# A second wait ahead of each group of row gathers in a graph-attention kernel

## The chip, the cores and the metric

The kernel runs on one core of a Trainium2 chip. The metric is the device time of one execution in microseconds (us). Before the change the median of three runs is 1049.22 us (1046.39 to 1049.32). A further execution was taken with the hardware profiler on; its numbers are used throughout.

## The reference

One layer of graph attention over 6250 nodes and 100000 edges, with a residual connection and a layer norm. The edges are sorted by their destination `dst`; the sources `src` are random.

```python
Q_h = (x @ Wq + bq).reshape(N, H, D)          # N 6250, H 8 heads, D 12
K_h = (x @ Wk + bk).reshape(N, H, D)
V_h = (x @ Wv + bv).reshape(N, H, D)
E = (edge_attr @ We + be).reshape(-1, H, D)   # 100000 edges
score = K_h[src_idx] * Q_h[dst_idx] / sqrt(D) * E
score = exp(clip(score.sum(-1, keepdims=True), -5.0, 5.0))
wV = segment_sum(V_h[src_idx] * score, dst_idx)
Z = segment_sum(score, dst_idx)
h_out = wV / (Z + 1e-06)
x = layernorm(x + h_out)
```

## The kernel before

The edges are cut into 99 groups: 96 of 1024 edges (8 tiles of 128), then three short ones of 8, 4 and 2 tiles. (In the code a group's number is `at` or `g`.) A starting phase comes first. TensorE multiplies all node rows by the weights; the products K and V go to a table `kv_table` in HBM, Q goes to `q_table`. Then the main loop takes group after group, with work on all engines:

- **GpSimd (POOL)** issues the gathers. One gather is one indirect DMA that fetches the K and V rows of 128 edges by their source index (L378). A group of 8 tiles takes 8 gathers, and all groups are issued one after the other, in order. The destination is `kv[:, k]`, a ring of 8 slots (`U = 8`, k is the group modulo 8). The first four groups are different: for them POOL gathers plain rows of x (`xg`, L376) while the table isn't yet there, and TensorE makes K and V of them (L508, L522). Groups 4 to 7 are the first that are gathered from the table, once it is written (`kv_out`). Group 8 and later ones use a slot a second time, so before the first gather of group `at` POOL waits until VectorE has formed the messages of group `at - 8` (`msg_done`, L366).
- **TensorE (PE)** has three kinds of work in each turn of the loop (`products`). In turn g it first transposes the queries times edge terms of group g+1 (`to_rows`, L452, needs `qe_done`). Then it makes the edge term and the query rows of group g+2 (`to_edges`, L435 and L441); after the last L441 of a group the semaphore `q_done` goes up by one. Then it waits for `msg_done` of group g and adds that group's messages into the sums (L497). At every fourth group it also turns a finished block of sums (L462) ahead of that.
- **VectorE (DVE)** does, in turn g (`arithmetic`): the product with the gathered keys (`qke`, L867, needs the gathers of group g), the query times edge product of the next group (`qe`, L787), the sum over a head (L876), the clip (L882), the placement matrix of the next group (L775), the messages (`msg`, L891), and the selection matrix of group g+3 (`pick`, L766; the profile shows this tile as `q_parts`, whose memory it uses). Steps of the layer norm of a finished block lie between.
- **ScalarE (ACT)** copies the edge term out of PSUM (L602) and takes the exponential (L616).
- **SyncE (SP)** issues the other loads. In turn g it waits for `q_done` to reach g+1 (L321) and then loads the query windows, the edge attributes and the relative indices of later groups (L231, L220, L215).

Nothing is reordered by a planner: each engine runs its own list in the written order, and semaphores alone hold the lists together. A second form of the pass (`first` is False) is compiled but is only run for inputs whose edges are not in the expected order.

Of the kernel before, what the change touches and what calls it, by code (L numbers as in the profile page):

```python
# [19 lines left out]
EPS_Z = 1e-6  # L20
EPS_LN = 1e-5
U = 8
TURNS = NB // U
XG = 4
KV_CHUNKS = (4, 6, 10, 10, 8, 6, 4, 2)
# [27 lines left out]
def lap(r, k, ring):  # L53

    return (U // ring) * r + k // ring + 1


def gnn_program(nc, xT, ones, xrows, src, dst_group, dst_tile, eaT, w_node, w_edge, out):
# [10 lines left out]
    with ctx:  # L69
        def sb(name, shape, dt):  # L70
            return ctx.enter_context(nc.sbuf_tensor(name, shape, dt))
# [6 lines left out]
        def sem(name):  # L78
            sems.append(ctx.enter_context(nc.semaphore(name)))
            return sems[-1]  # L80
# [5 lines left out]

        kv = sb("kv", [P, U, T, 2 * D], f32)
        kv_stage = kv[:].rearrange("p s t f -> p (s t) f")[:, 0:NR // P]
# [76 lines left out]
        turned, turned_up, conv_mm, conv_up = sem("turned"), sem("turned_up"), sem("conv_mm"), sem("conv_up")  # L165
        kv_in = [sem(f"kv_in{i}") for i in range(U)]
        ea_in = [sem(f"ea_in{i}") for i in range(EAR)]
# [8 lines left out]
        e_done, q_done, sum_done = sem("e_done"), sem("q_done"), sem("sum_done")  # L176
# [14 lines left out]
        def tiles(at):  # L191

            return TAIL_TILES[at - NB] if at >= NB else T

        def engine_turns(eng, body, unrolled):
# [3 lines left out]
            if unrolled:  # L199
                for at in range(NG + 1):  # L200
                    body(at // U, at % U, at)
                return
            for at in range(2 * U):
                body(at // U, at % U, at)
            with eng.Fori(2, TURNS - 1) as r:
                for k in range(U):
# [4 lines left out]
        def edge_pass(first):  # L211
# [23 lines left out]
            with nc.Block() as block:  # L235
# [119 lines left out]
                @block.gpsimd  # L355
                def _(pool):
                    if first:
                        nc.gpsimd.iota(node_id[:], pattern=[[0, 1]], base=0, channel_multiplier=1,
                                       allow_small_or_imprecise_dtypes=True).then_inc(ids_made, 1)
                        nc.gpsimd.iota(node_row[:], pattern=[[1, P]], base=0, channel_multiplier=0,  # L360
                                       allow_small_or_imprecise_dtypes=True).then_inc(ids_made, 1)

                    def gathers(at):

                        if at >= U:
                            pool.wait_ge(msg_done, at - U + 1)  # L366
                        if first and at == 0:
                            pool.wait_ge(idx_in, 16)
                        if first and at == XG:
                            pool.wait_ge(idx_rest_in, 16)  # L370
                            pool.wait_ge(kv_out, 16 * len(KV_CHUNKS))
                        k = at % U
                        for t in range(tiles(at)):
                            sources = bass.IndirectOffsetOnAxis(ap=idx[:, at * T + t:at * T + t + 1], axis=0)
                            if first and at < XG:
                                pool.indirect_dma_start(xg[:, k, t], None, xrows, sources).then_inc(xg_in[k], 16)  # L376
                            else:
                                pool.indirect_dma_start(kv[:, k, t], None, kv_table, sources  # L378
                                                        ).then_inc(kv_in[k], 16)

                    for at in range(NG):
                        gathers(at)
                    for s in range(U):
                        groups = len(range(s, NG, U)) - (1 if first and s < XG else 0)
                        missing = (T - TAIL_TILES[s]) if s < len(TAIL_TILES) else 0
                        pool.wait_ge(kv_in[s], 16 * (T * groups - missing))
                    if first:
                        for s in range(XG):
                            pool.wait_ge(xg_in[s], 16 * T)
                    nc.gpsimd.dma_reset()  # L390
# [630 lines left out]
```

## Time and profile before

| What | us |
|---|---|
| median of three runs | 1049.22 |
| profiled execution | 1042.78 |
| its span, first to last instruction | 1040.8 |
| POOL busy in the span | 767.4 |
| PE busy | 664.1 |
| DVE busy | 615.9 |
| ACT busy | 181.3 |

The profiled execution is 1.98 us longer than its span, and 6.4 us shorter than the median of the runs. In the busy time of POOL the gap of 0.30 us between two gathers isn't counted, so an engine that issues gathers without a stop shows up at about three quarters. All starts are counted from the first instruction.

### The profile page before, as it was taken

To read this page: it belongs to the slowest core of one execution; us is meant where nothing else is said; L and a number is where in the kernel's file an instruction comes from. 1 tells how busy PE (TensorE), PEld (TensorE's weight loads), DVE (VectorE), ACT (ScalarE), POOL (GpSimd) and SP (SyncE) were. 2 spreads that over 40 slices of the span, in tenths; PEclk is the share of its full clock that TensorE was granted. 3 is DMA by queue.
4 is the path that set the end of the run, shared out by engine and by line. 5 is a ranking of instruction groups with operands and counts; after the bars stand their busy time and mean duration, and the time that the engine had idled before them with its cause. 6 is when DMAs were issued, how large, how long until landed. Compare 5 with 4: busy or idle time off the path is not lost. (4 is left out here: it accounts for less than half of the span.)

```text
span 1040.8 us, 11935 instructions
## 1 busy us (share of the span) xinstructions
PE 664.1 (64%) x3376; PEld 442.5 (43%) x3376; DVE 615.9 (59%) x1205; ACT 181.3 (17%) x343; POOL 767.4 (74%) x788
## 2 busy tenths in 40 slices
PE   4998888655665466566655675765566556646663
PEld 4984555433343244334433443443334334433432
DVE  1434999655565466465556655664656456647554
ACT  2452222111111111111111111111111111111110
POOL 7673777777777777777777777777777777777772
PEclk9868999887788767767877887788778767876785
DMA  7787887656556646555665565465555654664531
GB/s 193 244 272 195 211 213 203 154 153 162 143 134 181 155 127 161 154 155 144 162 163 146 130 176 160 133 165 144 160 141 144 183 143 133 168 163 128 138 78 45
DMA packets 101083, 165.51 MB, mean 159 GB/s; under 512 B 45135, under 2 KB 63728, under 8 KB 101008
## 3 DMA queue, kind: packets, MB, share of 16 engines
q1 hardware_dynamic: 63987, 89.34, 31.4%
q0 software_dynamic: 37024, 75.35, 27.7%
q8 instruction: 28, 0.46, 0.2%
q14 instruction: 44, 0.36, 0.1%
HBM read 152.22 MB, written 12.39 MB: 158 GB/s over the span
## 5 line engine op out<-in xcount | busy, mean ns | idle before, releaser
L378 POOL DMA_INDIRECT kv<-kv_table,idx x750 | 736.1, 981 | 243.3 <-issue 226.4
L452 PE MATMUL psT<-identity,qe 96*128 96x96 f32 x782 | 114.1, 306 | 329.1 <-DVE qe L787 328.7
L867 DVE TENSOR_TENSOR qke<-psT,kv 128x768 f32<-128x768 f32 (+1 forms) x99 | 93.5, 945 | 340.2 <-DMA kv<-kv_table,idx 338.9
L435 PE MATMUL psE<-ea,we 97*96 97x512 f32 x392 | 259.0, 798 | 0.0
L452 PEld LDWEIGHTS psT<-identity,qe 96*128 96x128 f32 x782 | 91.9, 177 | 345.1 <-DVE qe L787 341.8
L497 PEld LDWEIGHTS psA<-place,msg 128*104 128x104 f32 x1564 | 165.3, 182 | 30.9 <-DVE msg L891 23.4
L497 PE MATMUL psA<-place,msg 128*104 128x104 f32 x1564 | 174.2, 267 | 3.6 <-DVE msg L891 0.8
L602 ACT ACTIVATE qe<-psE 96x1024 f32<-96x1024 f32 (+1 forms) x99 | 99.8, 1008 | 216.4 <-PE psE L435 216.3
L787 DVE TENSOR_TENSOR qe<-psQ,qe 96x1024 f32<-96x1024 f32 (+1 forms) x99 | 118.5, 1197 | 10.4 <-ACT qe L602 10.4
L616 ACT ACTIVATE msg<-clipped 128x64 f32<-128x64 f32 (+1 forms) x99 | 25.3, 256 | 550.7 <-DVE clipped L882 550.7
L435 PEld LDWEIGHTS psE<-ea,we 97*96 97x96 f32 x392 | 75.4, 217 | 78.3 <-issue 78.3
L775 DVE TENSOR_TENSOR place<-psI,rel_tile 128x832 f32<-128x832 f32 (+1 forms) x99 | 98.2, 992 | 0.8 <-PE psA L497 0.7
L891 DVE TENSOR_TENSOR msg<-kv,msg 128x768 f32<-128x768 f32 (+1 forms) x99 | 92.9, 939 | 0.1
L876 DVE TENSOR_REDUCE logit<-qke 128x64 f32<-128x768 f32 (+1 forms) x99 | 91.4, 923 | 0.0
L441 PE MATMUL psQ<-q_parts,qwin 126*96 126x512 bf16 x196 | 72.5, 457 | 0.3 <-DVE q_parts L766 0.3
L441 PEld LDWEIGHTS psQ<-q_parts,qwin 126*96 126x96 bf16 x196 | 30.3, 155 | 83.2 <-issue 83.1
L766 DVE TENSOR_SCALAR q_parts<-q_parts,query_id 126x1024 bf16<-126x1024 bf16 x99 | 47.8, 482 | 15.9 <-DMA q_parts<-rel_table 15.9
L376 POOL DMA_INDIRECT xg<-xrows,idx x32 | 30.7, 961 | 11.1 <-issue 9.5
L882 DVE TENSOR_SCALAR clipped<-logit 128x64 f32<-128x64 f32 (+1 forms) x99 | 21.6, 219 | 4.6
L405 PE MATMUL psE<-wn,xt 97*128 97x192 f32 x52 | 14.7, 429 | 14.6 <-DMA xt<-ones 12.3
L462 PE MATMUL psA<-identity,accT 104*128 104x104 f32 x73 | 14.7, 308 | 14.3 <-ACT accT L610 13.9
L839 DVE TENSOR_SCALAR ob<-yb,stat,spread 128x96 f32<-128x96 f32 x73 | 22.4, 363 | 0.0
(107 smaller groups left out, 332.3 us busy)
## 6 DMA issues: line engine op xcount, KB each, us to landing
ea<-eaT SPq DMA_DIRECT2D x99, 384.0 KB, 4.2
q_parts<-rel_table SPq DMA_DIRECT2D x99, 252.0 KB
kv<-kv_table,idx POOLq DMA_INDIRECT x750
qwin<-q_table SPq DMA_DIRECT2D x198, 23.6 KB
xb<-xrows SPq DMA_DIRECT2D x24, 144.0 KB, 4.2
out<-ob SPq DMA_DIRECT2D x24, 144.0 KB
q_table<-q_parts SPq DMA_DIRECT2D x4, 720.0 KB
kv_table<-kv SPq DMA_DIRECT2D x2, 960.0 KB, 7.1
```

The source lines that it names most:

```text
L378: pool.indirect_dma_start(kv[:, k, t], None, kv_table, sources).then_inc(kv_in[k], 16)
L435: last = nc.tensor.matmul(psE[0:D, h, 0:size], we[:], ea[:, k % EAR, edge:edge + size], start=True, stop=True)
L441: last = nc.tensor.matmul(psQ[0:D, h, 0:size], qwin[0:QR, k % QRING, h], pick[0:QR, k % 2, h * GE // 2:h * GE // 2 + size], start=True, st ...
L452: last = nc.tensor.transpose(psT[:, t % 2, t // 2 * D:(t // 2 + 1) * D], qe[0:D, k % 2, t * P:(t + 1) * P], identity[0:D, 0:D])
L497: last = nc.tensor.matmul(psA[0:ML, off:off + PW], msg[:, s, t], place[:, s, t], start=opens, stop=closes)
L602: nc.scalar.activation(qe[0:D, k % 2, 0:edges], psE[0:D].rearrange("d b e -> d (b e)")[:, 0:edges], ACT.Copy).then_inc(e_up, 1)
L766: nc.vector.tensor_scalar(pick[0:QR, k % 2], rel[0:QR, k % RELR], query_id[0:QR], None, ALU.is_equal).then_inc(pick_done, 1)
L775: nc.vector.tensor_tensor(place[:, k % 2, 0:nt], ps_ids[:, 0:PW].unsqueeze(1).broadcast_to([P, nt, PW]), rel_tile[:, bass.ds(g * T, nt)].u ...
L787: nc.vector.tensor_tensor(qe[0:D, k % 2, 0:edges], psQ[0:D].rearrange("d b e -> d (b e)")[:, 0:edges], qe[0:D, k % 2, 0:edges], ALU.mult). ...
L867: nc.vector.tensor_tensor(qke[:, 0:nt].rearrange("p (t b) d -> p b t d", **by_bank), psT[:, :, 0:nt // 2 * D].rearrange("p b (t d) -> p b ...
L876: nc.vector.tensor_reduce(logit[:, 0:nt * H], qke[:, 0:nt].rearrange("p t (h d) -> p (t h) d", h=H), AX.X, ALU.add).then_inc(logit_done, 1)
L891: nc.vector.tensor_tensor(msg[:, s, 0:nt, 0:D].rearrange("p t (h d) -> p t h d", h=H), kv[:, k, 0:nt, D:2 * D].rearrange("p t (h d) -> p t ...
```

## The change

A new constant `CLOSE`, equal to `U` (8), and a further wait of POOL. Before the first gather of each group `at` from 8 to 98, POOL now waits for `msg_done` as before and also for `q_done` to be at least `at - 1`. That is the point where TensorE has made the query rows of group `at - 2`. The new wait is only in the first form of the pass, the one that runs here.

```diff
@@ -20,6 +20,7 @@
 EPS_Z = 1e-6
 EPS_LN = 1e-5
 U = 8
+CLOSE = U
 TURNS = NB // U
 XG = 4
 KV_CHUNKS = (4, 6, 10, 10, 8, 6, 4, 2)
@@ -364,6 +365,8 @@
 
                         if at >= U:
                             pool.wait_ge(msg_done, at - U + 1)
+                        if first and at >= CLOSE:
+                            pool.wait_ge(q_done, at - 1)
                         if first and at == 0:
                             pool.wait_ge(idx_in, 16)
                         if first and at == XG:
```

No instruction of any engine changes its place. The lists of TensorE, VectorE, ScalarE and SyncE are the same row for row; in POOL's list 91 first gathers of a group wait for `q_done` and `msg_done` where they waited for `msg_done` alone.

## Rows read from the trace of the kernel before

**Rows 1.** The page, costliest group: count | busy us, mean ns | idle before.
```profile
L378 POOL DMA_INDIRECT kv<-kv_table,idx x750 | 736.1, 981 | 243.3 <-issue 226.4
```

**Rows 2.** Who waited for whom: engine line <- releaser: total us, times, longest us.
```profile
DVE qke L867 <- DMA kv<-kv_table,idx: 338.9, 76, 9.2
POOL kv L378 <- issue: 226.4, 743, 0.3
...
POOL kv L378 <- DVE msg L891: 14.3, 6, 12.8
```

**Rows 3.** The gathers of the table, L378: duration ns min/median/max, first and last start.
```profile
L378 POOL DMA_INDIRECT kv<-kv_table,idx x750: 942/946/1792, 45.6 to 1021.3; - x188
```

**Rows 4.** The chain that ended last: start, us, what.
```profile
1021.31 3.40 DMA kv<-kv_table,idx
...
1033.50 0.33 DVE ob L839
```

**Rows 5.** Timeline of POOL: start, duration, instruction, [idle before it <-releaser].
```profile
45.63 0.95 POOL L378 DMA_INDIRECT kv<-kv_table,idx  x1 [2.64 <-DMA kv_table<-kv]
...
85.42 0.95 POOL L378 DMA_INDIRECT kv<-kv_table,idx  x1 [0.30 <-issue]
99.17 0.94 POOL L378 DMA_INDIRECT kv<-kv_table,idx  x1 [12.80 <-DVE msg L891]
...
109.16 0.95 POOL L378 DMA_INDIRECT kv<-kv_table,idx  x1 [0.31 <-issue]
...
181.99 1.18 POOL L378 DMA_INDIRECT kv<-kv_table,idx  x1 [0.30 <-DVE msg L891]
```

**Rows 6.** Timeline of TensorE: ahead of the loop, then turns 4 and 5.
```profile
90.02 3.62 PE L435 MATMUL psE<-ea,we 97*96 97x512 f32 x4
...
118.19 0.59 PE L462 MATMUL psA<-identity,accT 104*128 104x104 f32 x3 [0.58 <-ACT accT L610]
...
119.28 1.88 PE L435 MATMUL psE<-ea,we 97*96 97x512 f32 x4
121.00 0.60 PE L441 MATMUL psQ<-q_parts,qwin 126*96 126x512 bf16 x2
...
127.44 0.60 PE L441 MATMUL psQ<-q_parts,qwin 126*96 126x512 bf16 x2
```

**Rows 7.** Timeline of SP, the loads that wait for the same value of q_done.
```profile
121.83 0.84 SPq L231 DMA_DIRECT2D qwin<-q_table  x2
```

**Rows 8.** Timeline of VectorE: messages of group 0, products of groups 1 and 2, keys of groups 8, 10 and 14.
```profile
97.95 0.95 DVE L891 TENSOR_TENSOR msg<-kv,msg 128x768 f32<-128x768 f32 x1
...
105.47 0.94 DVE L867 TENSOR_TENSOR qke<-psT,kv 128x768 f32<-128x768 f32 x1
106.33 1.21 DVE L787 TENSOR_TENSOR qe<-psQ,qe 96x1024 f32<-96x1024 f32 x1
...
140.04 0.95 DVE L867 TENSOR_TENSOR qke<-psT,kv 128x768 f32<-128x768 f32 x1
...
152.29 0.95 DVE L867 TENSOR_TENSOR qke<-psT,kv 128x768 f32<-128x768 f32 x1
...
176.68 0.96 DVE L867 TENSOR_TENSOR qke<-psT,kv 128x768 f32<-128x768 f32 x1 [0.41 <-DMA kv<-kv_table,idx]
```

**Rows 9.** First gather of group 60 on POOL, and the query rows of group 58 on TensorE.
```profile
635.21 0.95 POOL L378 DMA_INDIRECT kv<-kv_table,idx  x1 [0.30 <-issue]
...
614.65 1.06 PE L441 MATMUL psQ<-q_parts,qwin 126*96 126x512 bf16 x2
```

**Rows 10.** One long gather on POOL and the selection matrix made beside it on VectorE.
```profile
571.49 1.66 POOL L378 DMA_INDIRECT kv<-kv_table,idx  x1 [0.30 <-issue]
...
572.55 0.48 DVE L766 TENSOR_SCALAR q_parts<-q_parts,query_id 126x1024 bf16<-126x1024 bf16 x1
```

**Rows 11.** Stretches: busy us (x) of each engine, granted clock, DMA share, GB/s.
```profile
87.00:97.00 10.00, 6.50 (x23) 3.48 (x24) 4.74 (x6) 1.26 (x2) 0.00 (x0) 0.66 0.77 186
107.00:122.00 15.00, 13.04 (x80) 8.11 (x80) 14.77 (x23) 4.09 (x7) 11.34 (x13) 1.00 0.80 206
```

## The prediction, made before the changed kernel was run

> **What bounds the kernel now.** I read the costliest groups of the page first. The gathers of the table are 750 instructions of 0.981 us with a gap of about 0.30 us before each: 736.1 busy and 243.3 idle make 979.4 us of a span of 1040.8 [rows 1]. Then the table of waits: of POOL's idle time 226.4 us are 743 gaps of at most 0.3 us, in which it waited for nobody, and only one wait was long, 12.80 us for the first messages [rows 2, 5]. So from 99.17 us, the first gather of group 8, to the last gather at 1021.31 POOL issues without a stop. VectorE on the other hand waited for gathered rows 76 times, 338.9 us in all [rows 2]. The chain that ended last says the same: it goes back from the last layer-norm step at 1033.50 to the landing of the last gather and from there along POOL [rows 4]. The bound is therefore the issuing of gathers on POOL. TensorE and VectorE have room.
>
> Before 99.17 there is one hole. The gathers of groups 4 to 7 run from 45.63 to 86.37 (85.42 + 0.95). Group 8 needs the slot of group 0, and the messages of group 0 end at 98.90 (97.95 + 0.95); the gather starts 0.27 later [rows 5, 8]. Any time by which this hole gets longer is time in which the bounding engine stands still.
>
> **The change part by part.** It removes and moves nothing, and adds 91 waits, one at each group from 8 to 98. I split them into the first one, the later ones, and the price of a wait that is already met.
>
> *The wait at group 8.* It wants q_done at 7, the query rows of groups 0 to 6. By the code TensorE makes those of group 6 in turn 4 of the loop, after the messages of group 3 are summed; turn 4 is the first in which a block of sums is turned, and this L462 stands at 118.19 in the trace. So the L441 at 121.00 is group 6, and q_done is 7 at 121.60 (121.00 + 0.60) [rows 6]. SP waits for the very same value before its loads of turn 6, and it issues them at 121.83 [rows 7]. With the 0.27 that POOL takes to react, the first gather of group 8 starts at 121.87 in place of 99.17: **22.7 us later**. Can the work up to 121.6 come sooner when those gathers are gone? Turns 1 to 3 of VectorE have no wait worth the name and it needs none of the rows of group 8 there (it is at groups 1 to 4, whose rows landed or were made by then); without a row for a gain I take 0. POOL does nothing else in that time, so no work covers the 22.7.
>
> Does the end move by all of it? In the kernel before VectorE starts late and has a stock of gathered groups. It takes the keys of group 10 at 152.29, and first waits for a gather at 176.68, at group 14 [rows 8]. After that it is fed just in time to the end. A stock at the start doesn't help an engine that is fed just in time at the end, so the last landing moves by the full 22.7. Only the point where VectorE begins to starve comes sooner: from 109.16 to 99.17 a group takes POOL 10.0 us, so in the changed kernel the last gather of group 8 is issued about 130.7 and has landed before group 8 is wanted at 140.04, while the last of group 10 is issued about 151 and lands after 152.29 [rows 5, 8]. The wait moves, the sum doesn't.
>
> *The waits at groups 9 to 98.* Group 9 wants the query rows of group 7: done at 128.04 (127.44 + 0.60), against a gather that would start at 131.86 (109.16 + 22.7) [rows 5, 6]. Met, with 3.8 us to spare. For each later group q_done moves on by a turn of 5 to 7 us while VectorE catches up, and POOL by some 10 us, so the margin grows. In the steady part I take group 60: its first gather starts at 635.21, and the query rows of group 58 are done at 615.71, 19.5 us before [rows 9]. Both move together after the change. Price of a wait not yet met: 0.
>
> *A wait that is met.* POOL already carries one at each of these gathers, and the gap before it is 0.30 us as before a gather without one [rows 5]. Two waits at one instruction stand at VectorE's qe product (e_up and q_done): it starts at 106.33, before the instruction ahead of it has ended at 106.41, so no gap at all [rows 8]. By these rows the price is 0. The nearest bound above is another such gap of 0.30 us for each wait, 27 us for 91 (91 x 0.30), if POOL's sequencer took the second wait by itself and did not do it ahead; the bound below is 0. I take 0, since the pair on VectorE is the nearest row, and keep part of the 27 for the range.
>
> The Trainium skill has a figure for this: "Advanced Engine Details and Errata", section Network/Comms, gives 50 to 100 ns for a sequencer on trn2 to read a semaphore. An estimate from that page would be 91 times that, 4.6 to 9.1 us, if none of it were hidden; the sum would then be 27 to 32 us. The rows that have a wait and no longer gap speak against it.
>
> *Long gathers.* The usual gather takes 0.946 us, the mean is 0.981 [rows 1, 3]; over 750 the excess is 26.6 us (736.1 - 750 x 0.946). The one at 571.49 takes 1.66 and ends at 573.15; the selection matrix of a group on VectorE runs from 572.55 to 573.03 within it [rows 10]. If this is the cause, a selection matrix that is made while POOL stands still costs nothing. VectorE makes about one each turn, so some 95 of them share the 26.6 us, 0.28 each, and in the 22.7 us that POOL now waits there are four: 4 x 0.28 = 1.1 us less. I take this 1.1 off; its bounds are 0 and the 1.1 again (2.2), as layer-norm steps lie in that stretch too.
>
> "SBUF — State Buffer" of the Trainium skill, section "SBUF: two separate sides", says that while VectorE runs an instruction in a two-port mode GpSimd can't write its descriptors and so a gather stands still until that instruction ends. By that rule the row just read is such a block and agrees with it, ending 0.12 us after the selection matrix.
>
> Sum: 22.7 + 0 + 0 - 1.1 = 21.6 us. The profiled execution would go from 1042.78 to 1064.4 (its span from 1040.8 to 1062.4). The median of the runs lies 6.4 us above that execution, a difference that the trace doesn't explain and that should be there again: 1049.2 + 21.6 = **1070.8 us**.
>
> **The rivals.**
>
> *Each met wait costs POOL time.* Place: the 91 first gathers. At 0.10 us it is 9 us more (1080), at 0.30 us it is 27 us more (1098). For it: POOL has no slack anywhere, so every nanosecond counts, and its trace has no gather with two waits whose gap I can read cleanly. Against: the rows above. 7 in 100.
>
> *TensorE's clock rises later.* Ahead of the loop the edge term of a group takes 3.62 us, in turn 4 it takes 1.88 [rows 6]; the granted clock is 0.66 of the full 2.4 GHz over 87 to 97 us and 1.00 over 107 to 122 [rows 11], so the first stretch holds time at the lower level, 1.2 GHz. If an execution stayed at that level through turns 1 to 4, each would be 1.74 us longer by the edge term alone, q_done would be at 7 some 7 us later, and the time about 1078. For it: the hole now rests on TensorE, not on VectorE alone. Against: nothing that TensorE does before 121.6 is changed. 5 in 100.
>
> *The delay is absorbed.* If the stock of gathered rows covered the wait, the time would be 1049. For it: group 8 is used only at 140.04, 32 us after its last gather began in the kernel before. Against: that stock is used up at 176.68, and from then to the end VectorE waits for POOL [rows 2, 8]. 3 in 100. That the wait isn't in the way at all, since the value is reached in time, has the same time; the trace has it 22.4 us late at group 8.
>
> *Faster, since the long gathers go.* Place: all gathers. If with the waits the gathers fell between VectorE's instructions and the whole 26.6 us of excess went, the sum would be 22.7 - 26.6 = -3.9, 1045.3 us. It turns faster from the point where 25.8 us of the 26.6 are saved (22.7 + 0.3% of 1049). For it: the excess exists. Against: in the steady part the wait is met 19.5 us early and so moves no gather against VectorE. 1 in 100.
>
> **How the numbers follow.** The forecast has 84 in 100, with a range of its own of 1065 to 1076: the bounds of the long gathers, up to 0.05 us for each wait (4.6 us), and the spread of the runs of before. The range for 8 in 10 is 1064 to 1079; it takes in part of the first two rivals on the high side, and below it a base as low as the profiled execution. A measurement of this kernel tells a change from none beyond about 0.3%, 3 us. Slower by more than that are the forecast and the first two rivals, 96 in 100, of which I leave 1 to errors in my counting of groups: 95. Same: 3 and that one, 4. Faster: 1.
>
> **What would show it.** In the profile of the changed kernel the 33rd gather from the table starts at about 121.9 us, and the idle time before it is about 35.5 us (121.9 - 86.4), put down to TensorE's L441. All other gaps before gathers stay at 0.30, and the last gather starts at about 1043. VectorE's first wait for a gather is at group 10. Gaps above 0.30 at every eighth gather would show the first rival, an L441 of group 6 well after 121 the second. A last gather near 1021 after a start at 121.9 would make the prediction wrong in its main step, and so would further idle times of microseconds at later groups.

## The result

The changed kernel takes 1070.0 us (median of 9 runs, 1066.03 to 1072.23); the kernel before has 1046.39 (9 runs, 1041.91 to 1049.55). The ratio is 1.0223, with a 95% interval of 1.0198 to 1.0249: slower by 23.6 us. The profiled executions are 1068.38 and 1042.78 us.

The page of the changed kernel (costliest groups: count | busy us, mean ns | idle before):

```profile
span 1066.6 us, 12026 instructions
...
PE 666.2 (62%) x3376; PEld 444.5 (42%) x3376; DVE 616.5 (58%) x1205; ACT 181.5 (17%) x343; POOL 767.5 (72%) x788
...
L381 POOL DMA_INDIRECT kv<-kv_table,idx x750 | 736.4, 982 | 269.0 <-issue 227.3
```

The work is the same: the gathers are busy 736.4 us against 736.1 [rows 1]. Only the idle time before them grew, from 243.3 to 269.0, and that is 25.7 of the 25.8 us that the span got longer. There are 91 more instructions than the 11935 of before: one for each added wait.

The table of waits says where the idle time is (us in total, times, longest):

```profile
POOL kv L381 <- issue: 227.3, 746, 0.3
POOL kv L381 <- DVE msg L894: 38.1, 3, 37.5
...
DVE qke L870 <- DMA kv<-kv_table,idx: 360.7, 74, 9.5
```

The gaps of 0.3 are as before; one wait went from 12.8 to 37.5 us [rows 2]. VectorE waits 21.8 us longer for rows, since the rows now come later. The place, in the timelines of POOL, TensorE, SP and VectorE (start, duration, instruction, [idle before it]):

```profile
84.47 1.03 POOL L381 DMA_INDIRECT kv<-kv_table,idx  x1 [0.30 <-issue]
...
91.70 2.65 PE L438 MATMUL psE<-ea,we 97*96 97x512 f32 x4
...
98.12 3.62 PE L438 MATMUL psE<-ea,we 97*96 97x512 f32 x4
...
98.67 0.95 DVE L894 TENSOR_TENSOR msg<-kv,msg 128x768 f32<-128x768 f32 x1
...
122.86 0.60 PE L444 MATMUL psQ<-q_parts,qwin 126*96 126x512 bf16 x2
...
123.69 0.84 SPq L232 DMA_DIRECT2D qwin<-q_table  x2
124.21 0.94 POOL L381 DMA_INDIRECT kv<-kv_table,idx  x1 [37.46 <-DVE msg L894]
...
149.46 0.96 DVE L870 TENSOR_TENSOR qke<-psT,kv 128x768 f32<-128x768 f32 x1 [0.72 <-DMA kv<-kv_table,idx]
...
1047.29 0.97 POOL L381 DMA_INDIRECT kv<-kv_table,idx  x1 [0.30 <-issue]
```

The first gather of group 8 starts at 124.21 in place of 99.17, 25.0 us later, and the last gather at 1047.29 in place of 1021.31, 26.0 us later [rows 4, 5]. Between the two POOL issues 718 gathers in 924.1 us, 0.9 more than before. The 25.0 have three parts. The query rows of group 6 lie 22.43 us behind the old start in the trace of before (121.60 - 99.17). In this execution they come another 1.86 us later (123.46 against 121.60): TensorE's work ahead of the loop ends later (the edge term of group 1 starts at 91.70 against 90.02 [rows 6]), and its edge term in turn 0 takes 3.62 us against 3.06 in the trace of before:

```profile
96.79 3.06 PE L435 MATMUL psE<-ea,we 97*96 97x512 f32 x4
```

And POOL starts 0.75 after them.

Part of this is not the change. The messages of group 0, which no new wait touches, also end later in this execution: at 99.62 (98.67 + 0.95) against 98.90. So 0.7 of the 25.0 us is a later start of the whole loop, and the wait itself costs 24.3: the 23.8 us from the end of these messages to the query rows of group 6 (22.7 in the trace of before), and 0.48 of slower reaction. That distance of 22.7 differs from execution to execution: it is 22.4 in close14, 22.7 in only8, 22.9 in close12, 23.1 in single and 23.8 in close9. With the 0.48 the wait costs 22.9 to 24.3 us, and the 23.6 between the medians lie within that.

The profile puts the wait down to VectorE's messages, but those of group 0 were long done; the one that ended it is TensorE's L444. SP's start at 123.69, on the same value, points to that, and the run single shows it.

### The profile page after: what moved, and what is told of

It reads as the page before. It is cut to its first block and busy times, and to the rows that moved or that the text cites. A ratio compares the mean times of both kernels' runs of the same rounds, so it can differ in the third digit from the quotient of the medians.

```text
span 1066.6 us, 12026 instructions
## 1 busy us (share of the span) xinstructions
PE 666.2 (62%) x3376; PEld 444.5 (42%) x3376; DVE 616.5 (58%) x1205; ACT 181.5 (17%) x343; POOL 767.5 (72%) x788
## 3 DMA queue, kind: packets, MB, share of 16 engines
q0 software_dynamic: 37024, 75.35, 26.9%
## 5 line engine op out<-in xcount | busy, mean ns | idle before, releaser
L381 POOL DMA_INDIRECT kv<-kv_table,idx x750 | 736.4, 982 | 269.0 <-issue 227.3
L444 PE MATMUL psQ<-q_parts,qwin 126*96 126x512 bf16 x196 | 73.0, 460 | 1.0 <-DVE q_parts L769 1.0
L444 PEld LDWEIGHTS psQ<-q_parts,qwin 126*96 126x96 bf16 x196 | 30.5, 156 | 85.1 <-issue 85.1
L769 DVE TENSOR_SCALAR q_parts<-q_parts,query_id 126x1024 bf16<-126x1024 bf16 x99 | 47.7, 481 | 16.5 <-DMA q_parts<-rel_table 16.5
## 6 DMA issues: line engine op xcount, KB each, us to landing
qwin<-q_table SPq DMA_DIRECT2D x198, 23.6 KB
```

What stands on the lines that cost most here:

```text
L444: last = nc.tensor.matmul(psQ[0:D, h, 0:size], qwin[0:QR, k % QRING, h], pick[0:QR, k % 2, h * GE // 2:h * GE // 2 + size], start=True, st ...
L769: nc.vector.tensor_scalar(pick[0:QR, k % 2], rel[0:QR, k % RELR], query_id[0:QR], None, ALU.is_equal).then_inc(pick_done, 1)
```

## The experiments

Each ran beside the kernel before on the same chip. "Excess" is what the gathers into `kv` take over 0.946 us each: busy time of their group on the page, less the count times 0.946. It is 26.6 us before and 26.9 after (736.4 - 709.5).

**Which of the waits cost: four thresholds.** The edit is a number, or one comparison.

```diff
-CLOSE = U
+CLOSE = 14        # close14; 12 in close12, 9 in close9
```
```diff
-                        if first and at >= CLOSE:
+                        if first and at == CLOSE:        # only8
                             pool.wait_ge(q_done, at - 1)
```

> The new wait starts at group 14 in place of group 8; 85 of the 91 waits stay. One hole: in the trace of before the query rows of group 12 are done 3.7 us ahead of the first gather of group 14, so every wait is met, and the time is that of before (ratio 0.998 to 1.002); from the first gather of group 8 to the end of the last POOL takes 923 to 924 us and no gap before a gather is over 0.31 us. Rival, a met wait costs POOL time: with 0.05 us each it is 4 us over before, with 0.26 (all of the measured 23.6 us over 91 waits) 22 us over it, and the gaps ahead of a group's first gather are wider than the others.

Measured: ratio 0.999 (0.9965 to 1.0016). 85 waits that are met cost nothing that can be measured. From group 8 on, the mean gap before the first gather of a group and before any other is 0.305 us for both. POOL takes 925.8 us from the first gather of group 8 to the end of the last, where 923 to 924 were expected. The gaps are as expected; the 2.8 us more are in the gathers themselves, which are busy 738.9 us in this execution (736.1 before). Why these are longer no trace shows.

> The new wait starts at group 12. One hole: the query rows of group 10 are done at 145.5 us in the trace of before, its first gather of group 12 starts at 139.8, so POOL stands 5.7 us there plus some 0.5 us of reaction, once: 6 us over before (ratio 1.006). Rival, the stock of gathered rows absorbs the wait: 0. Rival, a met wait costs: the 22 us of the run with group 14 and 6 more.

Measured: ratio 1.0048 (1.0025 to 1.0070), 5.0 us on 1047.9. POOL has one more hole:

```profile
148.41 0.95 POOL L381 DMA_INDIRECT kv<-kv_table,idx  x1 [6.74 <-DVE msg L894]
```

It is 6.44 us longer than a gap of 0.30, where 6.2 were expected.

> The new wait starts at group 9, so group 8 is gathered as before. One hole: the query rows of group 7 are done at 128.0 against a gather at 109.2, 18.9 us and some 0.5 us of reaction: 19.4 us over before (ratio 1.0185), the hole is now between groups 8 and 9. Rival, absorbed by the stock, which is one group larger here: well below 19.

Measured: ratio 1.0158 (1.0126 to 1.0191), 16.5 us, a little under the 19.4 expected, with the interval reaching to 20.0. In its profile the old hole of 11.4 us ahead of group 8 is back, and one of 20.31 stands ahead of group 9. The stretch from the first gather of group 8 to the end of the last one is 20.1 us longer than before (943.4 us against 923.2), of which the new hole less a gap makes 20.0.

> The new wait at group 8 alone, the 90 others are gone. One hole: the same as the full change, 22 to 24 us over before (ratio 1.021 to 1.024), the first gather of group 8 at 121.9 to 124.3. Rival, met waits cost: faster than the full change by 90 times the price of one.

Measured: ratio 1.0216 (1.0177 to 1.0254), the loss of the full change with one of its 91 waits. The first gather of group 8 starts at 123.06. The four together say: the loss is the one hole at the first group that waits for `q_done`, by its length. No part of the stock of gathered rows or of the number of waits can be seen in it.

**The size of the reaction.** The wait for the messages is dropped where `q_done` stands in for it:

```diff
-                        if at >= U:
+                        if at >= U and not first:
                             pool.wait_ge(msg_done, at - U + 1)
```

> From group 8 on POOL waits for q_done alone; the wait for msg_done is left out, since q_done at this value comes after it by TensorE's order. One hole: 22 to 23 us over before, as with both waits. On the size: if the 0.75 us between the last query rows of group 6 and the first gather of group 8 (0.27 after msg_done in before) comes from two waits at one instruction, it is 0.27 here; if it is how long q_done takes to reach POOL, it stays 0.75.

Measured: ratio 1.0203 (1.0164 to 1.0242). TensorE's and POOL's timelines, and the table of waits:

```profile
122.54 0.60 PE L444 MATMUL psQ<-q_parts,qwin 126*96 126x512 bf16 x2
...
123.41 1.02 POOL L381 DMA_INDIRECT kv<-kv_table,idx  x1 [36.54 <-PE psQ L444]
...
POOL kv L381 <- PE psQ L444: 37.5, 4, 36.5
```

The gather starts 0.27 after the query rows (123.41 - 123.14), not 0.75. With two waits at one gather, of which one isn't met, POOL needs 0.48 us more; in the full change, close12, close9 and only8 it was 0.75 or 0.76 each time. The wait is now also put down to TensorE: where there are two, the profile named the other. "Perfetto Trace Analysis" of the Trainium skill, section Identifying Dependency Chains, says that an instruction that waits on several engines may have semaphore instructions put ahead of it; the 91 instructions more on the page agree.

**What makes gathers long.** This is the term of -1.1 us.

```diff
-                        nc.vector.tensor_scalar(pick[0:QR, k % 2], rel[0:QR, k % RELR], query_id[0:QR], None,
+                        nc.vector.tensor_tensor(pick ..., rel ..., query_row[0:QR] ... broadcast,
                                                 ALU.is_equal).then_inc(pick_done, 1)
```

> The kernel before with one change: the selection matrix on VectorE is made from two tensors (the indices, and a 256-column row of the query number read four times over) in place of one tensor and a scalar. If the long gathers come from the one-tensor form, which is the case the SBUF page describes, they are gone: POOL takes 897 us in place of 923 from group 8 to the end, 26 us less, and the time is about 1021 (ratio 0.975), less up to 1 us if the instruction gets longer than 0.48 us. If they come from anything that VectorE does at that point, or from the DMA queues, nothing changes (ratio 1.000).

Measured: ratio 1.0006 (0.9987 to 1.0025). The selection matrix got longer (0.48 to 0.69 us) and the excess stayed at 27.3 (736.8 - 709.5):

```profile
L380 POOL DMA_INDIRECT kv<-kv_table,idx x750 | 736.8, 982 | 245.7 <-issue 226.7
```

The expected 0.975 was missed, and the miss pointed on. In the trace of before 78 long gathers (over 1.0 us) overlap the messages (L891), which stand right ahead of the selection matrix, and 77 of these end 0.8 to 0.9 us after the messages. The long gather of [rows 10], which ends at 573.15, is one of them, 0.89 after the messages' end at 572.26:

```profile
571.32 0.94 DVE L891 TENSOR_TENSOR msg<-kv,msg 128x768 f32<-128x768 f32 x1
```

The product with the keys (`qke`) has the same form and size, but takes one input from PSUM. In the same trace 113 gathers overlap it, and none that is long ends behind it. The messages read two tensors from SBUF, and so did the new selection matrix: in this run 23 long gathers end 0.8 us after it. So the next two runs moved them apart, and then took one SBUF input away.

```diff
                         between(1)
+                        if at + 1 < NG:
+                            make_place(r, k + 1, at + 1)
...
                         between(2)
-                        if at + 1 < NG:
-                            make_place(r, k + 1, at + 1)
+                        if at + 3 < NG:
+                            make_pick(r, k + 3, at + 3)
```

> The kernel before with VectorE's list in another order: the placement matrix ahead of the clip, the selection matrix between the clip and the messages. In the traces so far a long gather ends 0.82 us after the messages (L891) end, whatever form the selection matrix has; it was only the next in line. If the messages, which read two tensors from SBUF, hold the gather, the excess over 0.946 us stays at 24 to 29 us, the ends stay at 0.8 after the messages, and no long gather is tied to the selection matrix; the time is that of before (0.998 to 1.003). If the selection matrix holds it, the ends move with it.

Measured: ratio 1.0215 (1.0169 to 1.0260); neither theory had that. The excess rose to 41.0 us:

```profile
L378 POOL DMA_INDIRECT kv<-kv_table,idx x750 | 750.5, 1001 | 244.3 <-issue 227.6
```

Gathers are long beside both instructions. Of the long ones 34 end 0.1 or 0.8 us after the selection matrix and 75 end 0.8 to 1.2 after the messages: that fits two holds. Back to back, as in the kernel before, one covers part of the other; apart they count twice. POOL's stretch from group 8 on grew by 14.6 us (937.8 against 923.2). The timed runs lost 22 us. The profiled execution is the shortest of the four, 1059.0 us, the others take 1067.2 to 1073.3; why those are longer no trace shows.

```diff
+                            nc.scalar.activation(ps_w[:, k % 2, 0:nt], clipped ..., ACT.Exp)
                             nc.scalar.activation(msg[:, k % 2, 0:nt, D:ML], clipped ..., ACT.Exp)
...
-                            msg[:, s, 0:nt, D:ML].unsqueeze(3) ...
+                            ps_w[:, s, 0:nt].unsqueeze(3) ...        # weights read from PSUM
```

> As the run with the other order, and the messages read their weights from PSUM (ScalarE takes the exponential twice, once there and once to SBUF for TensorE), so VectorE reads one tensor from SBUF and one from PSUM. If two SBUF tensors hold the gather, the excess falls to that of the layer norm's sum of rows (24 instructions, under 8 us): some 20 us less than before, ratio 0.981. If it is anything else that goes with the messages, the ratio is 1.000 to 1.003.

Measured: ratio 0.9868 (0.9836 to 0.9900), with the order of the run before. The excess is 14.0 us:

```profile
L379 POOL DMA_INDIRECT kv<-kv_table,idx x750 | 723.5, 965 | 245.1 <-issue 227.6
```

27 us of excess less than with the other order alone, by one operand in PSUM, and no long gather ends 0.8 or 0.9 us after the messages any more (9 end 1.2 us after them). So the messages held gathers because both inputs were in SBUF. The expected ratio of 0.981 was missed, and the expected excess of under 8 us too: 25 long gathers still end 0.1 us and 23 some 0.8 us after the selection matrix.

**The hole the other way.** Groups 8 and 9 go into memory that is free earlier.

```diff
+                return spare[:, at - U] if first and at in (U, U + 1) else kv[:, k]
...
+                        if first and at in (U, U + 1):
+                            pool.wait_ge(turned, 2 * XG)
-                        if at >= U:
+                        elif at >= U:
                             pool.wait_ge(msg_done, at - U + 1)
```

> The kernel before with one change: groups 8 and 9 are gathered into the memory of the x rows of groups 0 to 3, which is free once these are transposed, so they don't wait for the messages of groups 0 and 1. One hole, taken away: the first gather of group 8 at about 86.7 us in place of 99.2, group 10 waits for the messages of group 2 (110.5) and starts at 110.8 in place of 119.5; 8.7 us under before (ratio 0.992). Rival, the stock of gathered rows is what matters and a longer one at the start is worth nothing: 0.

Measured: ratio 0.9922 (0.9895 to 0.9948), 8.2 us on 1046, where 8.7 was expected. The two profiled executions lie 5.6 us apart (1037.22 and 1042.78): in this one the messages of group 0 end 1.0 us later, and the excess of all gathers is 3.2 us greater. POOL's timeline:

```profile
86.33 0.95 POOL L385 DMA_INDIRECT kv<-kv_table,idx  x1 [0.30 <-issue]
87.58 0.94 POOL L385 DMA_INDIRECT xg<-kv_table,idx  x1 [0.30 <-issue]
...
111.44 0.95 POOL L385 DMA_INDIRECT kv<-kv_table,idx  x1 [3.62 <-DVE msg L898]
```

No hole ahead of group 8, and 3.62 us ahead of group 10. Taking hole time away gives time back, as adding it costs time.

> Both of the changes before together, on the kernel before. If each acts on POOL's stream alone they add up: 34 to 35 us under before, about 1012 (ratio 0.967).

Measured: ratio 0.9931 (0.9906 to 0.9955), where 0.967 was expected. The spare memory alone acts; the two-tensor selection matrix adds nothing, as in the run on it.

> The messages from PSUM and groups 8 and 9 in the spare memory together. The two act on POOL's stream at different places and add up: 20 + 8 us under before, ratio 0.973; only the 8 (0.992) if the weights in PSUM change nothing.

Measured: ratio 0.9785 (0.9752 to 0.9819), 1024.7 us. 0.9922 times 0.9868 is 0.9791: the two add up. The 0.973 expected rested on the 20 us that the messages in PSUM had not given.

> The kernel with the weights in PSUM and the spare memory, and from group 3 on the selection matrix is made on ScalarE (a square of the difference, then one minus it, cut off at zero) in place of VectorE. Of the 14.0 us of excess over 0.946 us that are left there, most long gathers end 0.1 or 0.8 us after the selection matrix. If that instruction of VectorE holds them, the excess falls to 3 to 6 us and the time by 8 to 11 us more, ratio 0.969 against before; if it doesn't, the ratio stays at 0.978 and the long gathers only lose their neighbour. ScalarE gets about 2 us more to do in a group of 10, beside POOL.

Its core:

```diff
+                        nc.scalar.activation(apart[0:QR], rel[0:QR, k % RELR], ACT.Square, bias=query_neg[0:QR])
+                        nc.scalar.activation(pick[0:QR, k % 2], apart[0:QR], ACT.Relu, bias=one[0:QR], scale=-1.0)
...
-                        if at + 3 < NG:
-                            make_pick(r, k + 3, at + 3)
```

Measured: ratio 0.9689 (0.9662 to 0.9715), 1013.5 us, against 0.969 expected. The gathers into `kv` are 734 here (16 go to the spare memory), so the excess is 3.5 us (697.9 - 694.4):

```profile
L390 POOL DMA_INDIRECT kv<-kv_table,idx x734 | 697.9, 951 | 234.7 <-issue 222.9
...
L626 ACT ACTIVATE q_parts<-apart,one 126x1024 bf16<-126x1024 bf16 x96 | 110.2, 1148 | 3.1
L622 ACT ACTIVATE apart<-q_parts,query_neg 126x1024 bf16<-126x1024 bf16 x96 | 109.0, 1135 | 0.0
```

From group 3 on VectorE's selection matrix is gone, and with it nearly all long gathers: 9 are left. ScalarE has 219 us more to do, and the time still came out as expected; POOL's hole ahead of group 10 is 7.9 us here against 5.2 in the run before, and whether ScalarE's work is the cause of that wasn't tested. This version beats the changed kernel by 56 us and the one before by 33.

## Why the prediction held, and where it was off

- *The bound* was read rightly: POOL's stream of gathers, and a hole in it moves the end by its length. close12, only8 and spare show it in both directions.
- *The wait at group 8.* Forecast 22.7 us, measured 25.0 in the profiled executions and 23.6 between the medians. The mechanism is right and the term too small. The reaction was taken as 0.27 where two waits make it 0.75; that is a miss of 0.48. The rest is the scatter between executions, which one trace of before can't show: `q_done` came to 7 at 123.46 here, 122.31 in only8 and 123.14 in single, against 121.60, and in each of them the messages of group 0 ended later as well. By the distance between the two, 22.4 to 23.8 us, the 22.7 were well read.
- *The later waits* all met, cost 0: shown (close14, and the gaps of the changed kernel, 0.305 us before a group's first gather and before others). The 27 to 32 us that the prediction sets beside its sum leave out the -1.1 (with it they are 26 to 31); no run shows such a cost. The nearest row chosen, two waits on VectorE, led to the right value for a met wait, but said nothing of one that isn't met.
- *Long gathers, -1.1 us.* This step failed, and it is about half of the 2.0 us by which the sum fell short. The excess did not fall (26.6 to 26.9; in only8 it is 25.4, in close14 29.4, so one execution differs from the next by more than the term). Its cause was only half right: I took the selection matrix from a row that stood beside the long gather [rows 10]. The messages that end just ahead of it, at a steady 0.8 to 0.9 us before the gather's end, hold the gathers as well, as pick_two and msg_psum showed.
- *Where VectorE first starves.* I said group 10; it is group 9, at 149.46, since the hole was longer. The sum doesn't depend on it.
- *Who is named.* I expected the long wait to be put down to TensorE; the profile names VectorE's messages. Only with a single wait does it name TensorE.
- *The number.* 1070.8 was forecast and 1070.0 measured, closer than the working: the base was 1049.2 from three runs and is 1046.4 from nine, and the sum was 21.6 where 23.6 was found. The two misses cancel to 0.8, which is luck.
- *The rivals.* Absorption is excluded by close12, only8 and spare, a price of met waits by close14 and only8 (at most 0.02 us each, by the upper end of close14's interval). The rival of the clock came only in small: in turn 0 the edge term took 0.56 us more than in the trace of before (the granted clock over 97 to 107 us is 0.70 against 0.83), and by turn 1 both profiles have the short one, 1.88 us. The rival wanted the long one through turns 1 to 4. Faster by the long gathers did not come from the waits; but the excess that it named can be had, as the last runs show.

## What to carry to other kernels

When one engine issues without a stop from some point to the end, the length of each hole before or in its stream is the price in full, as it was here in both directions, and a wait that was met cost nothing. So for an added wait find the first instance and count how far its value lies behind the start that it delays; the later ones had 5 us (group 9) to 19 us (group 60) to spare in the changed kernel. And don't name the culprit of a stretched instruction from its neighbour in time: look for the one whose end is at a constant distance, and move the two apart.

## What the runs showed of the hardware

- A gather on POOL can be held while VectorE runs the messages, which read two tensors from SBUF, and while it runs the one-tensor selection matrix in bf16. Its end is then at a fixed distance, 0.8 us after the messages in most cases, and it takes up to 1.8 us in place of 0.946. With one input in PSUM the messages hold it no more (41.0 to 14.0 us of excess). "SBUF — State Buffer" of the Trainium skill, section "SBUF: two separate sides", names both: two-port modes, and two SBUF inputs against a GpSimd instruction that reads SBUF. The messages have two SBUF inputs and held gathers until one was in PSUM, so the runs agree with the second, if issuing a gather counts as an instruction that reads SBUF, which no row shows by itself. The prediction used only the first. The one-tensor selection matrix held gathers too, but that it runs in a two-port mode no row shows.
- A second wait at one gather costs 0.48 us when it is the one that holds it (0.75 or 0.76 us from the release in four runs, 0.27 in single), and nothing that can be measured when both are met.
